# Probability transposes ahead of the output projection, and a rounding remainder on VectorE in quarters, in a fused attention and feed-forward layer

### What does this kernel compute?

```python
h = layernorm(x)
q, k, v = h @ Wq, h @ Wk, h @ Wv          # 16 heads, 4 kv heads; half of each q, k is rotated
k, v = pool(k), pool(v)                   # first 3072 positions: means of 64 -> 48 keys; last 1024 kept
p = softmax(mask(q @ k.T * scale * exp(logit_scale)))
x = x + (p @ v) @ Wo
h = layernorm(x)
scale = top_k(h @ gate_w, 2).sum()        # per token
y = relu(h @ up_w)**2 @ down_w + (h @ expert_weight) * scale
x = x + layernorm(y) * gamma + beta
```

### Which lines change?

In TensorE's stream the first two transpose groups of block a-2 are issued ahead of the projection of step a instead of behind it; a third one, where there is one, stays behind. In VectorE's stream the copy of the first group moves from the end of the step to right behind the score pass. In ScalarE's stream the copy of the second group moves ahead of the exponential. The remainder of the second norm, one GpSimd subtraction of 128x2048 per token tile, becomes four VectorE subtractions of 128x512, two in each of two steps, each with a signal of its own; the transposes of the remainder wait for their own quarter.

```diff
--- before.py
+++ after.py
@@ -462,10 +462,6 @@
                                 ).then_inc(d_we[1], 16)
                 e.wait_ge(s_xd, XD + tt + 1)
                 e.tensor_tensor(out=xqt[tt % 3], in0=xqt[tt % 3], in1=betv, op=ALU.add).then_inc(s_x1b)
-                e.wait_ge(s_xn2b, tt + 1)
-                if tt >= 1:
-                    e.wait_ge(s_gtr, 8 * tt)
-                e.tensor_tensor(out=xn2lob, in0=xn2f, in1=xn2b, op=ALU.subtract).then_inc(s_lo)
             e.wait_ge(s_wv, NW)
             e.wait_ge(s_x1b, NQT)
             for m in range(NWU):
@@ -474,7 +470,7 @@
             e.dma_start(out=web[0], in_=IN['we'][:, :, 1024:1536].rearrange("k p c -> p k c")
                         ).then_inc(d_we[0], 16)
             e.wait_ge(s_gl, NQT)
-            e.wait_ge(s_lo, NQT)
+            e.wait_ge(s_lo, 4 * NQT)
             e.dma_start(out=wdb[0], in_=IN['wd'][0:8].rearrange("k p c -> p k c"),
                         max_dma_last_dim=8192).then_inc(d_wd[0], 16)
             e.wait_ge(s_we, 16)
@@ -530,8 +526,8 @@
 
                 if g == 0:
                     e.wait_ge(s_xn2b, tt + 1)
-                if g == 4:
-                    e.wait_ge(s_lo, tt + 1)
+                if g >= 4:
+                    e.wait_ge(s_lo, 4 * tt + g - 3)
                 transposes(bank, xn2b if g < 4 else xn2lob, 4 * (g % 4), s_gtr)
 
             def gate(tt):
@@ -544,6 +540,21 @@
                 for k in range(KD):
                     op = e.matmul(pv(3584, 8), xloT[:, k, :], wghv[:, k, :], start=False, stop=(k == KD - 1))
                 op.then_inc(s_gl)
+
+            def probability_transposes(n, g):
+
+                kt0, cnt = wgroups(n)[g]
+                G = wgb[n] + g
+                if g >= 2:
+                    wait_wide_group(e, n, g - 2)
+                elif n >= 1:
+                    wait_wide_group(e, n - 1, len(wgroups(n - 1)) + g - 2)
+                for i in range(cnt):
+                    kt = kt0 + i
+                    op = e.matmul(pv(512 * (3 + G % 2) + 128 * i, 128, 0, wrows(n, kt)),
+                                  Pb[n % 3][:, 128 * kt:128 * kt + wrows(n, kt)], diagb[n % 2],
+                                  start=True, stop=True)
+                op.then_inc(s_wt)
 
             def expert(c, tt):
 
@@ -732,30 +743,19 @@
                     e.matmul(pv(512 * i, 512), identb[:], wmk[:, 512 * (j - 6):512 * (j - 5)], start=False, stop=True)
                     e.matmul(pv(128 * wloc(n), NPOOL), q, KT2[ps, m // 4, LW:KTW], start=True, stop=True
                              ).then_inc(s_ws)
+                if 0 <= a - 2 < NW:
+                    e.wait_ge(s_wd, a - 1)
+                    for g in range(2):
+                        probability_transposes(a - 2, g)
                 tt, seg = side(a, 0)
                 if tt is not None:
-                    e.wait_ge(s_no, 12)
                     if tt == 6 and seg == 0:
                         e.wait_ge(s_wov, 16)
                     if a >= 1:
                         e.wait_ge(s_x1, a)
                     output_projection(tt, seg, 6)
-                if 0 <= a - 2 < NW:
-                    n = a - 2
-                    e.wait_ge(s_wd, n + 1)
-                    for g, (kt0, cnt) in enumerate(wgroups(n)):
-                        G = wgb[n] + g
-                        if g >= 2:
-                            wait_wide_group(e, n, g - 2)
-                        elif n >= 1:
-                            back = len(wgroups(n - 1)) + g - 2
-                            wait_wide_group(e, n - 1, back)
-                        for i in range(cnt):
-                            kt = kt0 + i
-                            op = e.matmul(pv(512 * (3 + G % 2) + 128 * i, 128, 0, wrows(n, kt)),
-                                          Pb[n % 3][:, 128 * kt:128 * kt + wrows(n, kt)], diagb[n % 2],
-                                          start=True, stop=True)
-                        op.then_inc(s_wt)
+                if 0 <= a - 2 < NW and len(wgroups(a - 2)) == 3:
+                    probability_transposes(a - 2, 2)
                 st, g0 = side_groups(a)
                 if st is not None:
                     if 8 * st + g0 >= 1:
@@ -881,8 +881,17 @@
 
             def second_norm(tt):
                 if tt >= 1:
-                    e.wait_ge(s_lo, tt)
+                    e.wait_ge(s_lo, 4 * tt)
+                    e.wait_ge(s_xn2b, tt)
                 normalize(NT + tt, xn2f, xqt[tt % 3])
+
+            def remainder(tt, g):
+
+                cs = slice(512 * g, 512 * (g + 1))
+                e.wait_ge(s_xn2b, tt + 1)
+                if tt >= 1:
+                    e.wait_ge(s_gtr, 8 * tt)
+                e.tensor_tensor(out=xn2lob[:, cs], in0=xn2f[:, cs], in1=xn2b[:, cs], op=ALU.subtract).then_inc(s_lo)
 
             def top_two(tt):
 
@@ -983,6 +992,12 @@
                         e.wait_ge(s_wp, n - 1)
                     e.tensor_scalar(out=negS[n % 2][:, 0:w], in0=pv(0, w), scalar1=-1.0, scalar2=3e38,
                                     op0=ALU.mult, op1=ALU.min, accum_out=col(76 + n % 2)).then_inc(s_wm)
+                if 0 <= a - 2 < NW:
+                    n = a - 2
+                    e.wait_ge(s_wt, wgb[n] + 1)
+                    if n >= 3:
+                        e.wait_ge(s_wv, n - 2)
+                    e.tensor_copy(PTs[n % 3][:, 0:512], pv(512 * (3 + wgb[n] % 2), 512)).then_inc(s_wtd)
                 tt, seg = side(a, 11)
                 if seg == 0:
                     top_two(tt)
@@ -1003,16 +1018,16 @@
                 tt, seg = side(a, 0)
                 if tt is not None:
                     residual(tt, seg, 6)
-                if 0 <= a - 2 < NW:
-                    n = a - 2
-                    e.wait_ge(s_wt, wgb[n] + 1)
-                    if n >= 3:
-                        e.wait_ge(s_wv, n - 2)
-                    e.tensor_copy(PTs[n % 3][:, 0:512], pv(512 * (3 + wgb[n] % 2), 512)).then_inc(s_wtd)
+                tt, seg = side(a, 6)
+                if tt is not None and seg < 2:
+                    remainder(tt, 2 * seg)
+                    remainder(tt, 2 * seg + 1)
             top_two(6)
             for seg in range(4):
                 residual(7, seg, (6, 3, 4, 5)[seg])
             second_norm(7)
+            for g in range(4):
+                remainder(7, g)
             top_two(7)
             for g in range(NG):
                 for m in range(8 * g, 8 * g + 8):
@@ -1085,6 +1100,15 @@
                 dst = (xn2Tv[:, 4 * g:4 * g + 4, 128 * tt:128 * (tt + 1)] if g < 4
                        else xloT[:, 4 * (g - 4):4 * (g - 4) + 4, :])
                 e.copy(out=dst, in_=pv(512 * bank, 512)).then_inc(s_gt)
+
+            def probabilities_out(n, g):
+                kt0, cnt = wgroups(n)[g]
+                G, rows = wgb[n] + g, NPOOL if cnt == 1 else 128
+                e.wait_ge(s_wt, G + 1)
+                if n >= 3:
+                    e.wait_ge(s_wv, n - 2)
+                e.copy(out=PTs[n % 3][0:rows, 128 * kt0:128 * (kt0 + cnt)],
+                       in_=pv(512 * (3 + G % 2), 128 * cnt, 0, rows)).then_inc(s_wta)
 
             def expert_out(c, tt):
 
@@ -1189,6 +1213,8 @@
                 tt, seg = side(a, 4)
                 if seg == 0:
                     rstd(NT + tt)
+                if 0 <= a - 2 < NW:
+                    probabilities_out(a - 2, 1)
                 if a < NW:
                     n = a
                     w = wcols(n)
@@ -1202,17 +1228,8 @@
                 tt, seg = side(a, 5)
                 if seg == 0:
                     rounded(tt)
-                if 0 <= a - 2 < NW:
-                    n = a - 2
-                    for g, (kt0, cnt) in enumerate(wgroups(n)):
-                        if g == 0:
-                            continue
-                        G, rows = wgb[n] + g, NPOOL if cnt == 1 else 128
-                        e.wait_ge(s_wt, G + 1)
-                        if n >= 3:
-                            e.wait_ge(s_wv, n - 2)
-                        e.copy(out=PTs[n % 3][0:rows, 128 * kt0:128 * (kt0 + cnt)],
-                               in_=pv(512 * (3 + G % 2), 128 * cnt, 0, rows)).then_inc(s_wta)
+                if 0 <= a - 2 < NW and len(wgroups(a - 2)) == 3:
+                    probabilities_out(a - 2, 2)
                 st, g0 = side_groups(a)
                 if st is not None:
                     transposed(st, g0, 7)
```

### What did one profiled run look like?

How to read it: one execution, slowest core, us unless ns; L and a number is a source line. 1 busy time by engine, 2 the same in 40 slices (tenths; PEclk the granted TensorE clock), 3 DMA queues, 4 the chain that set the end, 5 groups by cost and what they waited for, 6 DMA issues and landing times.

```text
span 1575.0 us, 21241 instructions; the slowest of 8 cores (1566.9 to 1575.0 us)
## 1 busy us (share of the span) xinstructions
PE 1365.0 (87%) x7883; PEld 657.8 (42%) x7883; DVE 556.9 (35%) x887; ACT 364.5 (23%) x654; POOL 225.5 (14%) x193
## 2 busy tenths in 40 slices
PE   2277894687776899999999999999999999999993
PEld 1134472343333544444444444444444444444441
DVE  5657605676443200013214214124123123132187
ACT  4547523454444321110010010110100100100132
POOL 1023302034222210000000000000000000000067
PEclk9999976798675899999999999999999999999997
DMA  9978207622100299291480570750930922911167
GB/s 230 281 201 237 97 2 165 110 108 108 54 28 27 36 175 151 39 153 23 62 141 13 88 127 0 117 98 0 148 67 8 168 39 33 156 26 23 18 218 236
DMA packets 45523, 157.90 MB, mean 100 GB/s; under 512 B 5360, under 2 KB 16240, under 8 KB 38000
## 3 DMA queue, kind: packets, MB, share of 16 engines
q0 software_dynamic: 31696, 86.72, 34.2%
q1 hardware_dynamic: 13728, 69.83, 13.0%
HBM read 226.48 MB, written 16.78 MB: 154 GB/s over the span
## 4 chain that ended last, share of the span: by engine, by line
PE 72%; DMA 12%; DVE 6%; issue 5%; ACT 3%; POOL 0%; DVEq 0%; POOLq 0%; ACTq 0%; SPq 0%
PE PSA L838 26%; PE PSA L823 21%; PE PSA L554 7%; DMA arena<-wu 7%; PE PSA L525 5%; PE PSA L578 4%; DMA arena<-xb 4%; DMA arena<-wq 2%; PE PSA L518 2%; PE PSA L730 1%; PE PSA L635 1%; DVE stat L851 1%; PE PSA L776 1%; PE PSA L732 1%; DVE arena L1011 1%
## 5 line engine op out<-in xcount | busy, mean ns | idle before, releaser
L838 PE MATMUL PSA<-arena 128*128 128x512 bf16 x2048 | 444.9, 379 | 6.2 <-DVE arena L1020 4.8
L823 PE MATMUL PSA<-arena 128*128 128x512 bf16 x2048 | 444.3, 379 | 3.3 <-DMA arena<-wu 2.1
L838 PEld LDWEIGHTS PSA<-arena 128*128 128x128 bf16 x2048 | 200.1, 98 | 249.7 <-issue 10.8
L823 PEld LDWEIGHTS PSA<-arena 128*128 128x128 bf16 x2048 | 199.8, 98 | 246.7 <-issue 6.9
L1031 DVE TENSOR_TENSOR arena<-PSA,arena 128x512 f32<-128x512 f32 x256 | 176.8, 691 | 231.3 <-PE PSA L838 231.1
L1242 ACT ACTIVATE arena<-PSA 128x1024 bf16<-128x1024 f32 x64 | 65.5, 1023 | 773.4 <-PE PSA L823 773.4
L1020 DVE TENSOR_TENSOR arena<-arena 128x1024 bf16<-128x1024 bf16 x64 | 44.3, 692 | 502.2 <-ACT arena L1242 502.2
L578 PE MATMUL PSA<-arena 128*128 128x512 bf16 x384 | 104.0, 399 | 16.4 <-DMA arena<-wq 14.2
L554 PE MATMUL PSA<-arena 128*128 128x512 bf16 x512 | 111.3, 379 | 1.0 <-ACT arena L1096 1.0
L494 POOL DMA_DIRECT2D arena<-wu x59 | 31.3, 530 | 433.1 <-PE PSA L823 433.1
L851 DVE BATCH_NORM_STATS2 stat<-arena 128x6 f32<-128x512 f32 x128 | 78.9, 679 | 27.9 <-DMA arena<-xb 27.8
(11 more groups left out here) (129 smaller groups left out, 1000.5 us busy)
## 6 DMA issues: line engine op xcount, KB each, us to landing
arena<-xb SPq DMA_DIRECT2D x40, 1024.0 KB, 11.7
arena<-wu POOLq DMA_DIRECT2D x64, 512.0 KB, 13.6
arena<-wd POOLq DMA_DIRECT2D x8, 4096.0 KB, 30.9
arena<-we POOLq DMA_DIRECT2D x4, 2048.0 KB, 25.2
x1sp<-arena SPq DMA_DIRECT2D x8, 1024.0 KB, 4.4
arena<-x1sp SPq DMA_DIRECT2D x8, 1024.0 KB, 8.8
out<-arena SPq DMA_DIRECT2D x14, 512.0 KB, 4.3
arena<-wq POOLq DMA_DIRECT2D x8, 512.0 KB, 15.3
```

Source lines behind the costliest of these rows:

```text
L823: op = e.matmul(pv(512 * pb, 512), wub[m % NWU][:, k, :], xn2Tv[:, k, 512 * seg:512 * (seg + 1)], start=(k == 0), stop=(k == KD - 1))
L838: op = e.matmul(pv(512 * (4 + c), 512), hv[:, k, 128 * tt:128 * (tt + 1)], wdb[g % 2][:, k, 512 * c:512 * (c + 1)], start=(k == 0), stop=( ...
```

### How fast was the old version?

| | |
|---|---|
| time, median of 3 runs | 1577.09 us (1573.83 to 1577.97) |
| profiled execution, its own time | 1576.64 us |
| its span on the slowest core | 1575.0 us (cores 1566.9 to 1575.0) |
| TensorE busy | 1365.0 us (87%) |
| VectorE / ScalarE / GpSimd busy | 556.9 / 364.5 / 225.5 us |
| the whole loop | about 293 to 531 us of the span |
| granted clock of TensorE, 298 to 342 us | 1.00 |
| granted clock, 374 to 408 / 408 to 449 / 449 to 488 / 488 to 531 us | 0.78 / 0.67 / 0.76 / 0.56 |
| granted clock, 650 to 1575 us | 0.99 |

### What was expected?

The prediction took TensorE's path, with its waits for VectorE's copy in the local-window loop, as the bound: 19 + 3 + 3 = 25 us off 1577 gives 1552 us, range 1538 to 1566 us.

### Faster or slower?

Faster: a run takes 1.8% less time than it did.

| | before | after |
|---|---|---|
| time, median | 1575.9 us (1573.8 to 1578.0, 4 runs) | 1548.1 us (1545.6 to 1549.0, 4 runs) |
| ratio, 95% interval | 1 | 0.9821 [0.9802, 0.9840] |
| profiled execution, its own time | 1576.64 us | 1547.97 us |
| its span on the slowest core | 1575.0 us | 1546.3 us |
| spans of the cores | 1566.9 to 1575.0 us | 1537.0 to 1546.3 us |

The account below looks back on a forecast made before the run.

Parts of the forecast that it names:

- The wait of the third group goes under the projection: In ten loop steps with a projection, the third transpose group's wait for VectorE's copy goes: 10 x 1.9 = 19 us.
- The clock: In the loop stretch at granted clock 0.67, denser TensorE work brings part back at the higher level: 3 us, perhaps 12.
- The steps without a projection: In the other six three-group steps, VectorE's copy now stands ahead of reciprocal and diagonal: 0.5 us each, 3 us.
- everything behind the loop only moves forward: Behind 531 us everything just moves forward with the loop's end, TensorE being busy nearly throughout; no separate gain.
- The subtraction on VectorE costs nothing: VectorE gains 2.8 us per tile; about even in short steps, with room in long ones; put at nothing.
- The stall under GpSimd: VectorE's diagonal product took 2.31 us during GpSimd's 4.07 us subtraction; this stall goes too, with no separate size given.
- The way to a slower kernel: VectorE's queue becomes the short steps' path, adding 19.3 us; the wait returns 12 us less: about 1583 us; slower 0.05.

### Why was the prediction right, and where its sizes were off?

The kernel before lost 30.5 us in 16 places where TensorE's third group of probability transposes waited for VectorE to empty a bank of PSUM, the memory that TensorE writes its results to. That wait, and the lower TensorE clock that went with it, is the main cause of the measured 28 us. With the wait taken away by another edit (the third group in a free part of another bank, nothing reordered) the kernel took 1543.9 us against 1575.5 before. With the new order but VectorE's copy left behind the residual it took 1590.8 us. With the subtraction alone moved from GpSimd to VectorE it took 1577.2 us, the ratio to before being 1.0008 [0.9998, 1.0018]; with the new order alone it took 1542.1 us.

**The wait of the third group goes under the projection: right, but its worth sized too high.** In the ten long steps with a projection I took 10 x 1.9 = 19 us off TensorE's path. These ten waits did go (19.2 us before and none after, on core 1 and on core 5), and the copy lies inside the projection in the timeline. But TensorE's idle time in the ten steps fell only 14.2 us on core 5 and 14.1 us on core 1, since part came back as another wait: the transposes of the normalized row waited 8.1 us in 7 times for ScalarE's copies before and 14.5 us in 12 times after, on core 1. ScalarE's 1.88 us rounding stands in its stream ahead of the copies that TensorE needs, and with TensorE earlier it shows: with the third group in another bank, and ScalarE's order as before, this wait grew as well, to 18.1 us in 14 times on core 5. So here the sum of the hidden waits was an upper bound, and the slack of the next engine had to be taken off.

**The clock: right direction, far too small.** I gave 3 us as the likely return and 12 as the possible one. It was 12.1 us on core 5 (TensorE's busy time for the same ten steps, 78.68 to 66.55 us, granted clock 0.68 to 0.80) and 13.3 us on core 1 (80.81 to 67.49 us). The reason was in the trace of the kernel before: the projection took 3.60 us in a long step, and in one of the first eighteen steps of the same core, core 2, it stood at

```profile
375.22 1.90 PE L525 MATMUL PSA<-arena 128*128 128x512 bf16 x8
```

On that core nine of the ten long steps had it at 2.7 us or more, and the granted clock from 408 to 449 us was 0.67. So much more than 3 us lay in the clock. In the kernel after, two of the ten steps on core 1 take 5.2 us, at a granted clock of 1.00, where the shortest of the ten on that core had been 9.4 us. "TensorE: Matmul & The Clock Gate" of the Trainium skill, section "What's actually happening", says that throttled is the default and activity releases the throttle. This case agrees in its direction: with the gaps gone in the ten steps the clock rose from 0.68 to 0.80, and in the dense stretch from 650 us on it was 0.99 already before. The two errors, 5 us too much waiting and 9 us too little clock, partly cancelled; that a sum of 25 came near the measured 28 is in this respect luck.

**The steps without a projection: about right.** I gave 3 us for the six long steps that have none, since VectorE's copy now stands earlier in its stream. On core 1 the waits in them fell from 11.1 to 6.7 us. The first three of them, from the starts of the score passes, went from 26.4 to 22.9 us on core 5 and from 26.5 to 22.9 us in the mean of the cores. The last three brought nothing more: from the last score pass to the end it is 1057.3 us before and 1057.5 us after. That also bears out the step that everything behind the loop only moves forward.

**The subtraction on VectorE costs nothing: wrong once the order is new.** Alone it was within 0.2% of nothing, as forecast. On top of the new order it costs 5.8 us: with the new order and the subtraction left on GpSimd the kernel took 1542.1 us, with both 1547.9 us, on the same chip. The step that failed was to price the move by busy time and slack on VectorE (2.8 us per tile into a queue with room). The queue did have room: the short steps differ by 0.5 us in the mean. The cost lies on all cores: in four executions of each the mean of the eight cores' spans was 1535.8 and 1541.3 us. Some 2 to 3 us of it lie behind the last score pass, where TensorE ran the same 136 products in 13.0 us at a granted clock of 0.50 instead of in 10.4 us at 0.79. Where the rest lies, and why the clock is lower there, stays open. So the change carries a part that takes back a sixth of what its other part gives (5.8 of 33.7 us).

**The stall under GpSimd: real, of no weight that shows.** I expected it to go with GpSimd's subtraction, after one row in which VectorE's small diagonal product took 2.31 us and ended with GpSimd's pass. After the change it is there still, under the GpSimd pass that remains (the residual bias): on core 1 the timeline has

```profile
308.86 4.51 POOL L464 TENSOR_TENSOR arena<-arena 128x2048 f32<-128x2048 f32 x1 [61.16 <-DVE arena L857]
...
311.60 1.82 DVE L1013 TENSOR_SCALAR arena<-identb,stat 128x128 bf16<-128x128 bf16 x1 [0.18 <-DVE stat L1009]
```

One ends at 313.37, the other at 313.42, and the product's median is 0.255 us. "SBUF — State Buffer" of the Trainium skill, section "SBUF: two separate sides", calls the port pair that GpSimd and some VectorE operations share an exclusive lock, held for a whole instruction; these two rows agree. Taking half of these passes away, with VectorE doing their work, moved the time by nothing that could be measured (1.0008); what the stall alone is worth no run separates from VectorE's added work.

**The way to a slower kernel** that I named was VectorE's queue as the path in the short steps, with 19.3 us on top. It did not happen: the first eighteen steps took 92.6 us before and 93.6 us after in the mean of the cores.

### What carries over to other kernels?

When a product waits for an engine to empty a PSUM bank, look at what stands ahead of the emptying copy in that engine's stream. Here moving the transposes ahead made the kernel slower (1590.8 us) until the copy moved with them, and a different bank did as much as the reordering (1543.9 us). Where the granted clock of a stretch is well under 1.00, idle time taken away there can be worth about twice its length (here 26.3 us for 14.2 us on core 5); price it from rows of the same work at both levels. Measure the halves of a change apart: the half that looked free cost 5.8 us of the 33.7 that the other half had brought.

### What did the runs show that I had not expected?

The cores of one execution can run the same steps at different granted clocks, and so can one kernel from execution to execution. In one profiled execution of the change its ten long steps took 69.2 to 78.2 us on the eight cores, in another 75.3 to 76.0 us; with the third group in another bank they took 72.6 to 80.0 us, and in the kernel before, with the waits in place, 100.8 to 103.5 us. The slowest core sets the kernel's time, so a mean over the cores and several executions tell more of a small difference than one trace does. Over whole spans the effect is small here: the slowest core was 10.2 us above the fastest in the mean of eight executions of the change, and 8.1 us in the mean of sixteen of the kernel before.
